# Two evictions of ScalarE moved inside the tick of a scan and mixture-of-experts kernel

## The edit

In ScalarE's list queries_out moves from tick 10 of a scan block to tick 11, at the same place in the tick. tile_out moves from behind the exponent of a tick to the end of the tick, behind tile_cols and the relus. TensorE's list stays.

```diff
                     if scan:
                         if STEP0 <= t < STEP0 + TB:
                             step_exp(s, t - STEP0)
-                    if u - DONE in TILE_AT:
-                        tile_out(TILE_AT[u - DONE])
                     if scan:
                         if t in (OLD + 5, OLD + 9):
                             old_rows(s, (t - OLD) // 8)
-                        if t == NEXT_Q and more:
+                        if t == NEXT_Q + 1 and more:
                             queries_out(s + 1)
...
                         tile_cols(TILE_AT[u - OUT])
                     if u - RELU in TILE_AT:
                         relu(TILE_AT[u - RELU])
+                    if u - DONE in TILE_AT:
+                        tile_out(TILE_AT[u - DONE])
```

## What the kernel has to compute

```python
def step(buf, q_i):
    ki = jnp.concatenate([buf, jnp.zeros((B, 1, D))], axis=1)
    scores = jnp.einsum('bwd,d->bw', q_i[:, None, :] * ki, w2_w) + w2_b[0]
    alpha = jax.nn.softmax(scores, axis=1)
    v_i = jnp.einsum('bwd,bw->bd', ki, alpha)
    return jnp.concatenate([buf[:, 1:, :], v_i[:, None, :]], axis=1), v_i
...
h = jax.nn.relu(jnp.einsum('bsd,df->bsf', x, w1) + bb1)     # per expert
y = jnp.einsum('bsf,fd->bsd', h, w2) + bb2
acc = acc + y * c[..., None]
```

## The kernel as it stood

| | |
|---|---|
| median of 3 runs | 946.94 us (944.27 to 947.03) |
| the profiled execution's own time | 945.58 us |
| its span | 943.8 us |
| TensorE busy | 682.6 us (72%) |
| VectorE busy | 667.9 us (71%) |
| ScalarE busy | 399.5 us (42%) |
| GpSimd busy | 398.5 us (42%) |
| granted TensorE clock, 320 to 780 us | 0.87 |
| granted TensorE clock, 780 to 850 us | 0.96 |

### Profiler output for the unedited kernel

How to read it: one execution, slowest core, us unless ns; L and a number is a source line. 1 busy time by engine, 2 the same in 40 slices (tenths; PEclk the granted TensorE clock), 3 DMA queues, 4 the chain that set the end, 5 groups by cost and what they waited for, 6 DMA issues and landing times.

```text
span 943.8 us, 26145 instructions
## 1 busy us (share of the span) xinstructions
PE 682.6 (72%) x7916; PEld 606.9 (64%) x7916; DVE 667.9 (71%) x3275; ACT 399.5 (42%) x1412; POOL 398.5 (42%) x510
## 2 busy tenths in 40 slices
PE   2244224279797978887897988789698987999960
PEld 2233223268676866776786777677687877999950
DVE  5776659986978786888878688887858886314313
ACT  0371001236362644545362544436264554665640
POOL 6642265431221524633340544333253554375614
PEclk9556556569897987999697889879699898998985
DMA  5560001234251524444252435333353564677743
GB/s 162 152 177 1 4 28 38 63 87 122 53 148 22 149 79 122 126 113 126 53 157 69 133 103 142 96 105 111 89 154 100 152 178 124 176 204 192 220 122 88
DMA packets 116250, 107.09 MB, mean 113 GB/s; under 512 B 15921, under 2 KB 88561, under 8 KB 116114
## 3 DMA queue, kind: packets, MB, share of 16 engines
q1 hardware_dynamic: 99954, 81.94, 32.0%
q0 software_dynamic: 9920, 20.34, 7.4%
q10 hardware_dynamic: 6240, 3.15, 1.2%
HBM read 75.22 MB, written 27.26 MB: 109 GB/s over the span
## 4 chain that ended last, share of the span: by engine, by line
PE 50%; DVE 29%; POOL 6%; issue 6%; ACT 5%; DMA 2%; SPq 1%; ACTq 1%; POOLq 0%; DVEq 0%
PE ps_h L969 15%; PE ps_y L987 12%; PE ps_wide L922 6%; PE ps_wide L944 3%; PE ps_y L988 3%; PE ps_wide L937 3%; DVE prod L1447 2%; PE ps_scan L902 2%; PE ps_x L962 2%; DVE col L1454 2%; ACT hid L753 2%; DVE h_rows L1206 1%; DVE cross L1457 1%; DVE stats L1155 1%; ACT wgt L740 1%
## 5 line engine op out<-in xcount | busy, mean ns | idle before, releaser
L969 PE MATMUL ps_h<-x_T,w_cur 128*128 128x128 f32 x1360 | 203.5, 297 | 10.9 <-ACT hid L753 7.9
L969 PEld LDWEIGHTS ps_h<-x_T,w_cur 128*128 128x128 f32 x1360 | 180.9, 206 | 34.7 <-issue 25.4
L753 ACT ACTIVATE hid<-ps_h,b_sb 128x128 f32<-128x128 f32 x680 | 194.5, 374 | 10.6 <-issue 9.7
L987 PE MATMUL ps_y<-w_sb,hid 128*128 x1360 | 185.8, 280 | 13.2 <-ACT y_out L761 8.6
L987 PEld LDWEIGHTS ps_y<-w_sb,hid 128*128 128x128 f32 x1360 | 166.7, 193 | 22.4 <-issue 22.3
L595 POOL TENSOR_TENSOR rstd<-mv,eps_t 128x4 f32<-128x4 f32 x32 | 6.4, 201 | 352.0 <-DVE mv L1161 266.5
L608 POOL DMA_INDIRECT xs_dram<-h_rows,slots x128 | 126.8, 991 | 37.7 <-issue 37.4
L740 ACT ACTIVATE wgt<-cross 128x1 f32<-128x1 f32 (+3 forms) x192 | 60.8, 317 | 135.8 <-DVE cross L1459 82.2
L1445 DVE SCALAR_TENSOR_TENSOR prod<-wgt,cross 128x1 f32<-128x1 f32 (+3 forms) x192 | 33.0, 172 | 85.0 <-ACT wgt L740 78.6
L761 ACT ACTIVATE y_out<-ps_y 128x128 f32<-128x128 f32 x170 | 47.0, 276 | 107.0 <-PE ps_y L988 103.9
L631 POOL DMA_INDIRECT yc<-y_dram,y_slots x72 | 71.4, 992 | 42.9 <-DMA out_dram<-yc 22.2
(11 more groups left out here) (221 smaller groups left out, 1313.7 us busy)
## 6 DMA issues: line engine op xcount, KB each, us to landing
w_cur<-in_L_ffn_W_dram SPq DMA_DIRECT2D x170, 256.0 KB
xg<-xs_dram SPq DMA_DIRECT2D x170, 64.0 KB
y_dram<-y_out SPq DMA_DIRECT2D x170, 64.0 KB
x_sb<-in_L_attn_feature_dram SPq DMA_DIRECT2D x64, 64.0 KB
ring_rows<-v_rows SPq DMA_DIRECT2D x44, 64.0 KB
out_dram<-yc SPq DMA_DIRECT2D x36, 64.0 KB
w_sb<-in_L_ffn_W_dram SPq DMA_DIRECT2D x8, 256.0 KB, 4.1
xs_dram<-h_rows,slots POOLq DMA_INDIRECT x128
```

Source lines behind the costliest of these rows:

```text
L753: m = act.activation(hid[:, i % 2, f, :], ps_h[:, i % 2, 128 * f:128 * (f + 1)], ACT.Relu, bias=b1_sb[:, e, f:f + 1])
L969: m = pe.matmul(ps_h[:, i % 2, 128 * f:128 * (f + 1)], w1_cur[:, i % WRING, 128 * f:128 * (f + 1)], x_T[:, i % 2, :], start=True, stop=True)
L987: pe.matmul(ps_y[:, 0:128], hid[:, i % 2, f, :], w2_sb[:, e, f, :], start=(f == 0), stop=False)
```

## Expected

The prediction took tiles to be bound by a TensorE-ScalarE loop through single-buffer ps_y, about 2.85 us against 2.19. It summed 946.9 + 32 (tail) + 56 (scan blocks) - 12 (queries) = 1023 us, range 980 to 1050.

## Measured

New time over old: 1.1076, so slower.

The changed kernel took 1048.92 us (1042.61 to 1052.21, 6 runs) against 946.34 us (943.72 to 951.02) of the kernel before: a ratio of 1.1076, with an interval of 1.1033 to 1.1119. The profiled execution took 1050.12 us, with a span of 1048.4 us.

The account below looks back on a forecast made before the run.

Parts of the forecast that it names:

- The main cause: Tail and scan blocks: tile_out behind tile_cols and relus closes a loop through single-buffer ps_y, near 0.7 us more per affected tile.
- The size of the loop: One period per tile: 1.38 us output to transpose end, 1.29 x_T to relus, 0.28 y_out, less about 0.1: about 2.85 us.
- The tail's term: Tail, behind the scan: 51 tiles, about 45 of them adjacent, each near 0.7 us slower: +32 us.
- The query copy's gain: ScalarE waited 23.3 us in 11 places for the query matmul; later queries_out saves half, 12 us.
- no gain to be had: ScalarE's 103.9 us wait for ps_y saves nothing, as the x_T copy behind it waits for a later TensorE instruction.
- the rival outcome: TensorE runs far enough ahead that single ps_y never binds; query waits leave the scan's chain: about 927 us; chance of faster 0.05.
- One reason: Scan blocks: exponents of the scan queue behind the later copy too, given as a reason for the +56 us there.

## Review

### Why the time rose by 102.6 us, and where the forecast of it was off

**The main cause was foreseen.** The copy of a tile's output out of PSUM, put behind the relus, closes a loop through the one output buffer in PSUM: an output can't start before the previous one is copied, and that copy now waits for the transpose after the previous output and for four relus. In the stretches of the tail without pauses, behind the scan, a tile took 2.12 to 2.19 us before and 3.44 us after. With the move of this copy alone the kernel took 1064.05 us. With both moves (the copy put last, the copy of the queries one tick later) and a second PSUM bank for the outputs of the tail, the tail went from 223.8 back to 170.5 us, its length before the change, and the kernel took 990.39 us. With both moves, but the copy behind the x_T copy (that of the transposed tile) and in front of the relus, it took 951.9 us. So the tail's half of the loss is shown to be the single buffer. For the scan's half a second buffer wasn't tried, so the buffer itself is not isolated there; but putting the copy in front of the relus removes 47.1 of its 51.9 us, and TensorE's wait for the copy in the scan blocks, 7.3 us before and 59.7 after, has grown by 52.4 us.

The Trainium skill, Perfetto Trace Analysis, "Matmuls", asks that independent groups of matmuls rotate through PSUM banks, so that the eviction of one runs under the next. The run with two banks in the tail agrees: 2.12 us for a tile with the copy last, against 3.44 us with one bank. The kernel before did without, because its copy stood first.

**The size of the loop was the step that failed.** The forecast took 2.85 us for a period of the loop, and so +32 us for the tail and +56 us for the scan blocks, and 1023 us in all; the time was 1048.92 us, near the top of its range. The 0.59 us missing were: 0.35 us from the end of y_out (920.50), the copy of the output, to the start of the output that it released (920.85); 0.11 us because output to end of transpose took 1.49 and not 1.38 us, of which 0.10 us is the first matmul, booked at 0.37 and not 0.28 us; 0.09 us because x_T to the end of y_out took 1.56 and not 1.47 us; and 0.04 us from the transpose to x_T.

The 0.35 us is mostly work of TensorE's queue. The queue took the copy's semaphore after 0.04 us (920.54), ran a register instruction from 920.64 to 920.79, and started the weight load at 920.85. Before the change the same register instruction ran from 872.32 to 872.46, while matmuls of the step before kept TensorE busy until the output started at 872.71, so it cost nothing and no row of TensorE showed it.

The tail's term came out at 53.3 us. In the scan blocks the late copy alone cost 654.8 - 589.5 = 65.3 us instead of 56, and that this came so near is luck. By the kernel's table of start ticks 90 tiles of the scan blocks follow a tile started one tick before (50 in the tail), where the forecast took about 80 (and 45). It counted the loop against 2.19 us, the pace of the tail; in the scan blocks the copies of such neighbours started 2.51 us apart on average before, and 3.45 us with the late copy alone. That makes 85 us, of which the other stretches of the scan gave back about 20.

**The query copy's gain failed as reasoned.** The forecast held that taking the queries one tick later removes waits of ScalarE and counted half of 23.3 us, 12 us. Moved alone, it made the kernel 1.0039 times as long (1.0012 to 1.0065). Of the 23.3 us, 9.1 were a single wait ahead of the scan blocks that the change doesn't touch, and for the other 14.2 us the waits in front of the copies that follow grew by 8.4. Next to the late output copy it did bring 1064.05 - 1048.92 = 15 us, near the 12 forecast, but by luck: probably because ScalarE is a link of the loop there, so that its wait for the queries, 28.7 us with the late copy alone, is on the path. No run isolates this.

**Two points held.** That ScalarE waited 103.9 us for outputs was no gain to be had: after the change it waited 197.2 us for the transposes behind them. And the rival outcome, TensorE so far ahead that the one buffer never binds, at 927 us, did not come: TensorE waited 107 times for the copy.

**One reason was too much.** The forecast let the scan's exponents suffer from queueing behind the later copy. With the copy in front of the relus a tick of ScalarE holds the same work ahead of the next exponent, and the scan blocks took 594.3 us and not 641.4. VectorE waited 87.0 us for exponents in them and not 134.3 (78.2 before the change). The exponents came late because the loop did.

### What to carry to other kernels

Before a copy out of a single PSUM buffer is moved inside an engine's list, follow it once round: what does the next writer of that buffer wait for, and what does the copy now stand behind? If one of these comes after that writer's previous turn, the two engines take turns instead of overlapping, and every tile pays the sum. Price such a loop with a handover for each change of engine and with the register work that a queue does between the release and the first instruction, and count a wait that vanishes as a gain only where the next instruction of that engine isn't waiting for the same producer.

### What the runs showed of the hardware

The step from ScalarE to TensorE was dearer than that from TensorE to ScalarE, but not because of the semaphore. From the end of the output copy to the first matmul that it released it was 0.35 us in the changed kernel (920.50 to 920.85) and 0.34 us with the copy in front of the relus (875.86 to 876.20); from the end of the transpose to the x_T copy it was 0.04 us (922.34 to 922.38, 875.37 to 875.41). TensorE's queue took the copy's semaphore just as soon: 0.04 us after the copy's end, the median of 51 outputs in the tail of the changed kernel. The other 0.31 us went by with a register instruction in the queue (median 0.14 us) and until the first weight load started. The ends of matmuls are modelled in the trace, so the 0.04 us behind the transpose is less sure.

The first matmul of an output is booked longer where it starts less than 0.09 us after that register instruction: 0.36 to 0.38 us in 110 of 120 such outputs of the changed kernel, against 0.26 to 0.28 us in 38 of the other 50. Why is open.
